# An attention and expert kernel: new layout of the PSUM banks, second projection for the rotation's exchange of halves, and a share of the softmax's subtraction on ScalarE

**Profiler page.** One profiled execution on the slowest core, in us unless ns is written; L12 is line 12 of the kernel. 1 busy time (PEld: TensorE's weight loads), 2 busy tenths in 40 slices (PEclk: granted clock), 3 DMA queues, 4 the chain that ended last, 5 costly groups with the idle time before them and its releaser, 6 DMA issues.

```text
span 337.9 us, 10249 instructions
## 1 busy us (share of the span) xinstructions
PE 302.2 (89%) x3808; PEld 250.2 (74%) x3808; DVE 274.9 (81%) x585; ACT 202.5 (60%) x620; POOL 176.0 (52%) x171
## 2 busy tenths in 40 slices
PE   0783769998889889799999999999999999999995
PEld 0772436665566566499999999999999996666664
DVE  5869899999999999976876966966866656888885
ACT  3752134644565464567676776776777778666642
POOL 2620007777767777026566566665665664299000
PEclk9999556999999999999999999999999999999999
DMA  8999997111111111502222232222232000993211
GB/s 225 245 163 181 155 338 192 58 49 57 49 50 57 50 57 52 135 10 71 60 63 75 57 85 64 65 61 64 60 85 73 29 30 19 266 249 114 67 32 34
DMA packets 47537, 32.48 MB, mean 96 GB/s; under 512 B 3786, under 2 KB 44269, under 8 KB 47488
## 3 DMA queue, kind: packets, MB, share of 16 engines
q1 hardware_dynamic: 43168, 23.36, 31.6%
q0 software_dynamic: 4320, 8.47, 7.7%
HBM read 16.47 MB, written 15.80 MB: 96 GB/s over the span
## 4 chain that ended last, share of the span: by engine, by line
PE 72%; DVE 19%; issue 5%; DMA 1%; ACT 1%; DVEq 0%; POOL 0%; SPq 0%
PE y_ps L560 19%; PE t_ps L551 19%; PE s_ps L456 9%; PE t_ps L487 7%; PE y_ps L510 4%; DVE sb_mx L898 4%; DVE sb_probs L902 3%; PE y_ps L516 3%; PE m_ps L523 3%; DVE sb_rsum L910 3%; PE v_ps L543 2%; DVE sb_rope_products L695 2%; PE qk_ps L400 2%; PE y_ps L422 2%; DVE sb_rope_products L691 2%
## 5 line engine op out<-in xcount | busy, mean ns | idle before, releaser
L376 POOL DMA_INDIRECT token_results<-sb_ys,sb_xs x71 | 84.6, 1191 | 65.4 <-ACT sb_ys L654 52.8
L647 ACT ACTIVATE sb_hT<-t_ps,sb_wl 128x128 f32<-128x128 f32 x284 | 81.2, 369 | 38.6 <-PE t_ps L551 37.2
L355 POOL DMA_INDIRECT slot_rows<-sb_xn,sb_pos x64 | 62.6, 978 | 51.9 <-DVE sb_late L851 31.8
L560 PE MATMUL y_ps<-sb_wl,sb_hT 128*128 128x128 f32 x568 | 75.2, 275 | 0.0
L551 PE MATMUL t_ps<-sb_xsT,sb_wl 128*128 128x128 f32 x568 | 75.1, 275 | 0.0
L932 DVE COPY sb_wl<-sb_expert_weights 128x1156 f32 x71 | 55.0, 774 | 20.8 <-issue 20.8
L560 PEld LDWEIGHTS y_ps<-sb_wl,sb_hT 128*128 128x128 f32 x568 | 69.1, 192 | 0.4 <-issue 0.4
L551 PEld LDWEIGHTS t_ps<-sb_xsT,sb_wl 128*128 128x128 f32 x568 | 69.0, 192 | 0.3
L628 ACT ACTIVATE sb_probsT<-t_ps 128x1024 f32<-128x1024 f32 x32 | 32.8, 1025 | 54.5 <-PE t_ps L487 54.3
L456 PE MATMUL s_ps<-sb_km,sb_rot 32*64 32x256 f32 x384 | 34.5, 430 | 11.9 <-DVE sb_probs L902 9.3
L898 DVE TENSOR_REDUCE sb_mx<-s_ps 128x16 f32<-128x1024 f32 x32 | 39.0, 1219 | 5.1 <-PE s_ps L456 5.1
(11 more groups left out here) (107 smaller groups left out, 359.3 us busy)
## 6 DMA issues: line engine op xcount, KB each, us to landing
slot_rows<-sb_zeros SPq DMA_DIRECT2D x1, 4680.0 KB, 33.3
sb_xs<-slot_rows SPq DMA_DIRECT2D x36, 130.0 KB, 2.3
sb_expert_weights<-in_L_ffn_w SPq DMA_DIRECT2D x1, 2048.0 KB, 37.2
sb_expert_weights<-in_L_ffn_w SPq DMA_DIRECT2D x8, 256.0 KB, 6.1
sb_xn<-token_results SPq DMA_DIRECT2D x3, 512.0 KB, 5.0
sb_expert_weights<-token_results SPq DMA_DIRECT2D x3, 512.0 KB, 6.8
out<-sb_acc SPq DMA_DIRECT2D x3, 512.0 KB, 6.2
sb_acc<-in_L_attn_x SPq DMA_DIRECT2D x3, 384.0 KB, 5.4
```

What stands on the lines that cost most here:

```text
L355: pool.indirect_dma_start(xg_dram, bass.IndirectOffsetOnAxis(ap=pos[:, k, t:t + 1], axis=0), xn[:, t, :], None).then_inc(scattered[h], 16)
L376: pool.indirect_dma_start(y_dram, bass.IndirectOffsetOnAxis(ap=xs[:, u, ICOL:ROW].bitcast(I32), axis=0), ys[:, w, :], None, bounds_check=T ...
L560: mm = pe.matmul(y_ps[:, 2, :], hT[:, m % 2, f, :], wl[:, m % RING, W_2 + f * C:W_2 + (f + 1) * C], start=(f == 0), stop=(f == FC - 1))
L647: ins = act.activation(hT[:, m % 2, f, :], t_ps[:, FC * (m % 2) + f, :], ACT.Gelu, bias=wl[:, m % RING, W_B1 + f:W_B1 + f + 1])
```

**Timings so far.**

- time, median of 3: 339.58 us (338.72 to 340.07)
- profiled execution: 339.75 us, span 337.9 us
- busy in the span: TensorE 302.2, VectorE 274.9, ScalarE 202.5, GpSimd 176.0 us
- 100 to 140 us (ahead of the experts), 40 us: TensorE 34.98, VectorE 39.36, ScalarE 21.80 us busy
- 146 to 295 us (mostly experts), 149 us: TensorE 148.74, VectorE 105.72, ScalarE 110.17 us busy
- 296 to 338 us (attention behind the experts), 42 us: TensorE 37.68, VectorE 34.30, GpSimd 16.31 us busy
- chain that ended last: TensorE 72%, VectorE 19%, issue 5% of the span

**Computes.**

```python
xn = layernorm(x)                                  # no weights
q, k, v = split(xn @ w_attn.T)                     # 16 heads of 8, chunks of 64 tokens
q, k = rope(q), rope(k)                            # halves of 4: [x1*c + x2*s, -x1*s + x2*c]
p = softmax(q @ k.T / sqrt(8))                     # within each chunk of 64
attn = (p @ v) @ w_proj.T
top2, w = softmax of the two best of xn @ gate_w + gate_b       # 8 experts
ffn = sum over the two of w * (gelu(xn @ w1[e] + b1[e]) @ w2[e] + b2[e])
out = x + attn + ffn
```

**Change tried.**

- Scores lie in four PSUM banks, one for each of the four row groups, and are issued without a wait between two halves. The banks of the projections are given up: projections of queries and keys share a bank with the values projection ahead of the experts, and use a bank of the scores later; the output projection moves to the bank of the weighted values.
- For the pairs ahead of the experts a second projection, with the halves of the weights' columns exchanged, takes the place of VectorE's shuffle.
- ScalarE subtracts the maximum of the fourth row group of the scores for the tiles ahead of the experts, in four instructions.
- The output projection of the first 28 tiles is copied by ScalarE to the room of the used transposed tokens, and added later by GpSimd, instead of into the residual by VectorE. The order of GpSimd's groups changes.
- On TensorE values projection and output projection move behind the transposes; 22 tiles of attention instead of 20 stand ahead of the experts.

```diff
@@ -175,13 +176,11 @@
         got = [xn[:, :, 0:C], wall[:, :, :].rearrange("p e w -> p (e w)")[:, 0:TILES * C].rearrange("p (t c) -> p t c", c=C)]
 
 
-        qk_ps = ctx.enter_context(nc.psum_tensor("qk_ps", [P, 4, P], F32))
-        qk2_ps = qk_ps[:, :, :].rearrange("p (s u) c -> p s (u c)", s=2)
         v_ps = ctx.enter_context(nc.psum_tensor("v_ps", [P, 4, P], F32))
-        s_ps = ctx.enter_context(nc.psum_tensor("s_ps", [P, NJ * NG, CHUNK], F32))
+        s_ps = ctx.enter_context(nc.psum_tensor("s_ps", [P, NG, 4 * P], F32))
+        s4_ps = s_ps[:, :, 0:NJ * CHUNK].rearrange("p g (j k) -> p g j k", j=NJ)
         t_ps = ctx.enter_context(nc.psum_tensor("t_ps", [P, 8, P], F32))
         y_ps = ctx.enter_context(nc.psum_tensor("y_ps", [P, 4, P], F32))
...
 
         def values_bank(t):
 
-            return s_ps[:, 0:4, :].rearrange("p (a h) k -> p a (h k)", a=2) if t == TILES - 1 else y_ps[:, 0:2, :]
+            return s_ps[:, 0, 0:2 * P].rearrange("p (a q) -> p a q", a=2) if t == TILES - 1 else y_ps[:, 0:2, :]
+
+        def pair_bank(pair):
+
+            bank = v_ps[:, :, :].rearrange("p a c -> p (a c)") if pair < LATE_PAIR else s_ps[:, NG - 1, :]
+            return bank.rearrange("p (s c) -> p s c", s=2)
+
+        def result_bank(m):
+
+            return v_ps[:, 3, :] if m == SLOT_TILES - 1 else y_ps[:, 3, :]
+
+        def kept(ts):
+
+            return xnT[:, ts.start * P:ts.stop * P].rearrange("p (t c) -> p t c", c=C)
 
         def rot_of(pair):
...
                     sp.wait_ge(tile_done, ADD_ORDER.index(g) + 1)
                 else:
 
-                    sp.wait_ge(acc_done, GROUPS[g + 1])
+                    sp.wait_ge(acc_done, GROUPS[g + 1] - KEPT)
                 sp.dma_start(out_t[:, ts, :], acc[:, ts, :]).then_inc(out_done, 16)
             sp.wait_ge(out_done, 16 * (len(GROUPS) - 1))
...
+
+
+            pool.wait_ge(wT_copied, 2)
+            halves = wqk[:, :, :].rearrange("p s (h u d) -> p (s h) u d", u=2, d=HD // 2)
+            swapped = wqks[:, :, :].rearrange("p s (h u d) -> p (s h) u d", u=2, d=HD // 2)
+            for u in range(2):
+                pool.tensor_copy(swapped[:, :, u, :], halves[:, :, 1 - u, :]).then_inc(wqks_ready, 1)
 
 
...
                 pool.wait_ge(part_done, a + 1)
                 if g < FIRST_ADDED:
 
-                    pool.wait_ge(acc_done, GROUPS[g + 1])
+                    pool.wait_ge(o_kept, GROUPS[g + 1])
+                    pool.tensor_tensor(got[1][:, ts, :], got[1][:, ts, :], kept(ts), ALU.add).then_inc(kept_added, 1)
+                    pool.wait_ge(kept_added, sum(a < FIRST_ADDED for a in ADD_ORDER[:a + 1]))
                 pool.tensor_tensor(acc[:, ts, :], acc[:, ts, :], got[1][:, ts, :], ALU.add).then_inc(tile_done, 1)
 
...
@@ -395,10 +417,25 @@
 
             def project(pair):
 
+                if pair < LATE_PAIR:
+
+                    wait_from(pe, vbd_ready, 2 * pair - 4)
+                    wait_from(pe, sines_done, pair)
+                if pair == LATE_PAIR:
+
+                    pe.wait_ge(sub_by_act, EXPERTS_BEHIND)
                 wait_from(pe, prod_done, pair)
                 for s in range(2):
-                    mm = pe.matmul(qk2_ps[:, s, :], wqk[:, s, :], xnT[:, 2 * pair * P:2 * (pair + 1) * P], start=True, stop=True)
+                    mm = pe.matmul(pair_bank(pair)[:, s, :], wqk[:, s, :], xnT[:, 2 * pair * P:2 * (pair + 1) * P], start=True, stop=True)
                 mm.then_inc(qk_done, 1)
+
+            def project_swapped(pair):
+
+                wait_from(pe, vbd_ready, 2 * pair - 3)
+                pe.wait_ge(prod_done, pair + 1)
+                for s in range(2):
+                    mm = pe.matmul(pair_bank(pair)[:, s, :], wqks[:, s, :], xnT[:, 2 * pair * P:2 * (pair + 1) * P], start=True, stop=True)
+                mm.then_inc(sqk_done, 1)
 
             pe.wait_ge(consts_in, 16)
...
 
 
...
-            def scores(m, groups):
+            def project_values(n):
+
+                wait_from(pe, vbd_ready, n - 2)
+                if n % 2 == 0:
+                    pe.wait_ge(prod_done, min((n + 2) // 2 + 1, LATE_PAIR))
+                else:
+                    pe.wait_ge(sines_done, min((n + 1) // 2 + 1, LATE_PAIR))
+                if n == EXPERTS_BEHIND + 1:
+
+                    pe.wait_ge(xsT_ready, SLOT_TILES)
+                    pe.wait_ge(biased, SLOT_TILES)
+                pe.matmul(v_ps[:, 0, :], xnT[:, (n - 2) * P:(n - 1) * P], wv[:, :], start=True, stop=True).then_inc(v_done, 1)
+
+            def scores(m):
 
                 here = P * (m % 2)
-                for g in groups:
-                    gs = slice(GRP * g, GRP * (g + 1))
-                    for c in range(2):
+                for c in range(2):
+                    for g in range(NG):
+                        gs = slice(GRP * g, GRP * (g + 1))
                         cs = slice(CHUNK * c, CHUNK * (c + 1))
                         ks = slice(here + CHUNK * c, here + CHUNK * (c + 1))
-                        mm = pe.matmul(s_ps[cs, NJ * g:NJ * (g + 1), :], rot_of(m // 2)[gs, 0, ks], km[gs, m // 2 % 2, :, ks],
+                        mm = pe.matmul(s4_ps[cs, g, :, :], rot_of(m // 2)[gs, 0, ks], km[gs, m // 2 % 2, :, ks],
                                        start=True, stop=True)
                 return mm
 
             def attention(n, part, has):
                 if part == 0:
-                    if has(2):
-
-                        wait_from(pe, vbd_ready, n - 2)
-                        if n == EXPERTS_BEHIND + 1:
...
                         pe.wait_ge(km_ready, 2 * ((n - 1) // 2) + 2)
                         wait_from(pe, sub_done, n - 1)
-                        scores(n - 1, (0, 2)).then_inc(s_half, 1)
+                        wait_from(pe, sub_by_act, min(n - 1, EXPERTS_BEHIND))
+                        if n == EXPERTS_BEHIND + 1:
+
+                            pe.wait_ge(prod_done, TILES // 2)
+                        scores(n - 1).then_inc(s_done, 1)
                 if part == 1:
-                    if has(1):
-
-                        pe.wait_ge(s_half, n)
-                        scores(n - 1, (1, 3)).then_inc(s_done, 1)
-                if part == 2 and has(2):
-
-                    pe.wait_ge(sub_done, n - 1)
-                    wait_from(pe, pT_ready, n - 2)
-                    if n == EXPERTS_BEHIND + 1:
-
-                        pe.wait_ge(hT_ready, SLOT_TILES)
-                    for s in range(8):
-                        mm = pe.transpose(t_ps[:, s, :], pr[:, n % 2, 2 * s:2 * s + 2, :].rearrange("p h k -> p (h k)"), ident)
-                    mm.then_inc(t_done, 1)
+                    if n == EXPERTS_BEHIND:
+                        project_values(n)
+                    if has(2):
+
+                        pe.wait_ge(sub_done, n - 1)
+                        wait_from(pe, sub_by_act, min(n - 1, EXPERTS_BEHIND))
+                        wait_from(pe, pT_ready, n - 2)
+                        if n == EXPERTS_BEHIND + 1:
+
+                            pe.wait_ge(hT_ready, SLOT_TILES)
+                        for s in range(8):
+                            mm = pe.transpose(t_ps[:, s, :], pr[:, n % 2, 2 * s:2 * s + 2, :].rearrange("p h k -> p (h k)"), ident)
+                        mm.then_inc(t_done, 1)
...
+                        pe.wait_ge(yT_ready, n - 3)
+                        if n == EXPERTS_BEHIND + 1:
+
+                            pe.wait_ge(biased, SLOT_TILES - 1)
+                        pe.matmul(y_ps[:, 2, :], yT[:, n % 2, :], wp[:, :], start=True, stop=True).then_inc(o_done, 1)
+                    if has(2) and n != EXPERTS_BEHIND:
+                        project_values(n)
                 if part == 3:
                     if has(3):
...
                             pe.wait_ge(sub_done, TILES)
                         else:
                             wait_from(pe, yT_ready, n - 3)
-                        if n == EXPERTS_BEHIND + 1:
-
-                            pe.wait_ge(biased, SLOT_TILES)
+                            wait_from(pe, o_kept, min(n - 3, KEPT))
+                            wait_from(pe, acc_done, n - 3 - KEPT)
                         into = values_bank(n - 3)
                         vbd_a = vbd[:, a, :, :].rearrange("p q w -> p (q w)")
                         for c in range(2):
...
                         mm.then_inc(y_done, 1)
-                    if has(4):
-
-                        pe.wait_ge(yT_ready, n - 3)
-                        wait_from(pe, acc_done, n - 4)
-                        pe.matmul(m_ps[:, 0, :], yT[:, n % 2, :], wp[:, :], start=True, stop=True).then_inc(o_done, 1)
                     if n % 2 == 1 and (n + 3) // 2 < LATE_PAIR:
 
                         project((n + 3) // 2)
+                    if n % 2 == 0 and 0 < (n + 2) // 2 < LATE_PAIR:
+                        if n == 0:
+                            pe.wait_ge(wqks_ready, 2)
+                        project_swapped((n + 2) // 2)
 
...
```

(209 more changed lines are left out.)

**After the run.** The kernel now needs 1.4% more time.

The changed kernel takes 343.92 us (343.52 to 345.35) where the kernel before takes 339.15 us in the same comparison: a ratio of 1.014, 95% interval 1.0109 to 1.0171, slower by 1.4%, a small change but clear of the noise. The profiled execution took 343.52 us with a span of 341.7 us.

What follows compares the result with a forecast made beforehand. The prediction took a loop through ScalarE's queue, 5.1 us a tile, to bound the kernel ahead of the experts and VectorE, 3.65 us, behind them. It summed 339.6 + 13 - 2.5 - 12.5 + 2 to about 340 us, range 332 to 347.

Steps and rivals of the forecast that it cites:

- The loop through ScalarE: Ahead of the experts, the next scores wait for ScalarE's spread, exponential and subtraction: about 5.1 us a tile against 4.92.
- One reading of the kernel before: Ahead of the experts in the kernel before, the scores were said to wait for VectorE's subtraction; tiles take 4.92 us on average.
- The front: Ahead of the experts, 18 steady steps at 5.1 us for 16 at 4.92 were to cost 13 us.
- routing and hand-over: Routing, where VectorE is full too, and the hand-over to the experts were to give back about 2.5 us.
- The part behind the experts: Behind the experts, ten tiles at 3.65 us, set by VectorE, for twelve at 4.09 were to save 12.5 us.
- additions and GpSimd: Behind the experts, additions for the last four tiles and GpSimd's longer adding before the last stores may take 2 us.
- The way to a faster end: Ahead of the experts, ScalarE's pieces overlap until TensorE's 4.4 us a tile bounds; end near 328 us; chance of faster 0.38.

**Why the prediction came out as it did.**

The time forecast was 340 us, no change, with a range of 332 to 347; 343.92 us was measured, 1.4% slower and clear of the noise. The loop and the sum ahead of the experts came as forecast; most of the 4 us lies behind the experts, where the gain was taken too large.

- **The loop through ScalarE: right, and the main cause.** The prediction said that the scores of a tile would wait for ScalarE's subtraction, which stands in its queue behind the spread of the values and the exponential, these behind TensorE's projections and transposes, and these behind the scores: 5.1 us a tile ahead of the experts, in place of VectorE's 4.92. The steps are 5.07 us. That this loop made the change slower is shown: with the subtraction of all row groups left on VectorE, and the rest of the change as it is, the step is 4.59 us and the time 333.49 us, 10.4 us less than with the share on ScalarE and 1.9% faster than the kernel before. The relief was 0.26 us of VectorE's time a tile (a subtraction of 0.96 us instead of 1.22); the loop cost 0.48 us a step. One reading of the kernel before was too wide: its scores wait for VectorE, 0.70 us, at every second tile only; at the others TensorE comes straight from a projection. The average of 4.92 us doesn't hang on it.
- **Not a matter of the order on ScalarE alone.** With ScalarE's subtraction put ahead of the spread of the values, the kernel took 347.03 us. Then the spread came late, and the projection into the bank that it reads waited 0.99 us for it in every second step.
- **The front: right in sum.** 18 steps for 16 were to cost 13 us, routing and hand-over to give back 2.5. In the profiled executions 13.4 and 3.8 us (2.4 before tile 3, 1.4 at the hand-over). So the experts start 9.64 us later, where 10.5 were forecast.
- **The part behind the experts: mis-sized.** Ten steps of 3.65 us for twelve of 4.09 were to save 12.5 us, and additions and GpSimd to take 2 of it. The undisturbed steps are 3.62 to 3.9 us, but the stretch gave back 5.67 us, not 10.5. Of the 2 us, GpSimd's part cost nothing that shows: its adding ended at 331.7 us, 10 us before the end. The additions of the last tiles do cost, but as part of something larger. What took the gain was 3.7 us of a stop of TensorE and the lower clock behind it, for which the prediction had no term, and 2.4 us of a longer drain at the end, where each tile's weighted values wait for the output projection and addition of the tile before; the small rest lies in steps above 3.65 us. With the first store of results held back the stop fell from 2.44 to 1.06 us and the time to 342.08 us. The drain is read from the traces alone: it is 14.2 to 14.7 us in all five kernels with the change and 12.1 in the kernel before, and no run took it away.
- **The way to a faster end.** The prediction's rival was that ScalarE's pieces overlap until TensorE's 4.4 us a tile bounds the front, with an end near 328 us. They didn't: on ScalarE spread, exponential and subtraction follow one another, their starts 0.88 and 0.92 us apart.
- **The two tiles moved ahead of the experts.** With 20 tiles ahead of the experts instead of 22 the kernel took 342.86 us, so their place is worth about 1 us, no more than the scatter.

**What to carry to other kernels.**

Work given to an engine with idle time goes into a queue, and the consumer waits for all that stands ahead of it there: follow the loop through the new queue, start to start, before counting the relief. A bank shared between two uses can close the loop again when the queue is reordered, so try the change without the moved piece first. Where the rest of a change shortens a stretch, look for what the shorter stretch collides with at its end.

**What the runs showed of the hardware.**

- Scores of four row groups into four banks take 0.69 us together, where two halves in two banks with a wait between them took 1.40. That agrees with the Trainium skill, "TensorEngine Tiling (Array Packing)", Gotcha 1: PSUM Pressure, by which row tiles that work at the same time write to different banks.
- TensorE can stop, it seems for want of instructions. In each of the five kernels with the change it stops once for over 1 us between two matmuls of one tile, with no semaphore to wait for: for 2.44, 2.43, 2.10 and 2.73 us, and for 1.06 us when a store of 512 KB was held back. Each time it goes on 1.23 to 1.35 us after a 16 KB block of instructions has landed; in three of them the stop stands behind the same 24th matmul of a row, at 315 to 320 us. The Trainium skill, "Runtime: NRT & Kernel Launch", Instruction fetch mechanics, tells of instructions streamed in blocks of 16 KiB and calls the cost mostly hidden; ahead of the experts the trace agrees, with 13 blocks between 50 and 150 us and no such stop, and behind them it doesn't at one block of seven. That the stop is the load's is inferred from this timing, the place and the effect of the store; why that block comes so late, and why the kernel before has no such stop, stays open.
- After 2.44 us without a matmul the granted clock stood at 0.50, the level of 1.2 GHz, from 317.9 to 321.1 us, and the scores there took 1.16 us instead of 0.69.
